# Four graph layers on one core: the third layer's row sums, elu and order rebuilt, and the negated means moved from VectorE to GpSimd

**Profile.** One profiled execution on the slowest core, in us unless ns is written; L12 is line 12 of the kernel. 1 busy time (PEld: TensorE's weight loads), 2 busy tenths in 40 slices (PEclk: granted clock), 3 DMA queues, 4 the chain that ended last, 5 costly groups with the idle time before them and its releaser, 6 DMA issues.

```text
span 848.1 us, 18684 instructions
## 1 busy us (share of the span) xinstructions
PE 758.9 (89%) x6577; PEld 654.0 (77%) x6577; DVE 673.4 (79%) x1330; ACT 522.9 (62%) x806; POOL 592.9 (70%) x464
## 2 busy tenths in 40 slices
PE   5899999999699999999999999998877888878997
PEld 5888888888577777777777777776766777767997
DVE  4777767677888888888988888887788888888994
ACT  3644555444577767677676777676566666555562
POOL 2523232232599899988889998998488888779873
PEclk9999999999999999999999999999999999897999
DMA  6441000000000000000000000000000000001233
GB/s 213 150 142 31 0 0 0 0 0 0 2 2 0 0 0 0 1 0 0 0 0 0 0 0 0 0 0 0 1 1 0 0 0 0 0 1 50 100 124 124
DMA packets 20913, 19.95 MB, mean 24 GB/s; under 512 B 1696, under 2 KB 20768, under 8 KB 20896
## 3 DMA queue, kind: packets, MB, share of 16 engines
q1 hardware_dynamic: 20896, 19.73, 7.1%
HBM read 11.34 MB, written 8.39 MB: 23 GB/s over the span
## 4 chain that ended last, share of the span: by engine, by line
POOL 33%; issue 31%; DVE 17%; PE 12%; ACT 5%; POOLq 1%; DMA 0%; DVEq 0%; SPq 0%; ACTq 0%
POOL pr L1037 7%; PE ps L244 6%; POOL pr L1044 5%; POOL rstd L990 5%; POOL xs L1000 4%; POOL xs L1068 3%; DVE wstage L660 3%; DVE st L544 3%; DVE mx L665 3%; PE ps L511 3%; DVE sums L670 2%; POOL p L1072 2%; POOL e L1076 2%; ACT h_t L813 2%; ACT pr L860 2%
## 5 line engine op out<-in xcount | busy, mean ns | idle before, releaser
L1037 POOL TENSOR_TENSOR pr<-wstage,mx 128x1024 f32<-128x1024 f32 x64 | 121.5, 1898 | 28.5 <-DVE mx L665 28.5
L1044 POOL TENSOR_TENSOR pr<-pr,rinv 128x1024 f32<-128x1024 f32 x64 | 120.7, 1897 | 14.2 <-DVE rinv L675 14.2
L807 ACT ACTIVATE xn<-xs,nmr,rstd 128x256 f32 (+1 forms) x192 | 99.6, 592 | 23.3 <-POOL nmr L992 23.3
L660 DVE TENSOR_TENSOR wstage<-ps,maskb 128x1024 f32<-128x1024 f32 x64 | 78.0, 1219 | 35.4 <-PE ps L353 35.0
L855 ACT ACTIVATE pr_t<-ps 128x512 f32<-128x512 f32 x128 | 72.6, 592 | 45.5 <-PE ps L366 45.5
L860 ACT ACTIVATE pr<-pr 128x1024 f32<-128x1024 f32 x64 | 67.9, 1061 | 41.7 <-POOL pr L1037 41.6
L670 DVE TENSOR_REDUCE sums<-pr 128x8 f32<-128x1024 f32 x64 | 78.0, 1219 | 19.0 <-ACT pr L860 19.0
L544 DVE BATCH_NORM_STATS2 st<-xs 128x6 f32 (+1 forms) x256 | 89.3, 411 | 4.3 <-DMA xs<-in_x_dram 4.3
L366 PE MATMUL ps<-ident,pr 128*128 128x128 f32 x512 | 78.9, 288 | 8.1 <-POOL pr L1044 6.8
L665 DVE TENSOR_REDUCE mx<-wstage 128x8 f32<-128x1024 f32 x64 | 78.1, 1220 | 2.2
L1021 POOL TENSOR_TENSOR rnrm<-nrm,expo 128x4 f32<-128x4 f32 x16 | 31.6, 1973 | 65.2 <-DVE nrm L625 65.2
(11 more groups left out here) (162 smaller groups left out, 2190.1 us busy)
## 6 DMA issues: line engine op xcount, KB each, us to landing
xs<-in_x_dram SPq DMA_DIRECT2D x16, 512.0 KB, 3.5
out_dram<-xs SPq DMA_DIRECT2D x15, 512.0 KB, 2.9
out_dram<-xs SPq DMA_DIRECT2D x2, 256.0 KB, 2.2
wq<-in_L_gnn_Wq_dram SPq DMA_DIRECT2D x1, 256.0 KB, 3.7
wk<-in_L_gnn_Wk_dram SPq DMA_DIRECT2D x1, 256.0 KB, 3.8
wv<-in_L_gnn_Wv_dram SPq DMA_DIRECT2D x1, 256.0 KB, 4.0
w_o<-in_L_gnn_Wo_dram SPq DMA_DIRECT2D x1, 256.0 KB, 5.2
wstage<-in_L_gnn_Wq_dram SPq DMA_DIRECT2D x1, 256.0 KB, 5.4
```

Of the source, the lines that this page charges most:

```text
L660: dve.tensor_tensor(sc[:, b2], ps[:, 0:R, b2 * C * N:(b2 + 1) * C * N].rearrange("p r (f n) -> p r f n", f=C), maskb[:].unsqueeze(1).unsqu ...
L807: i = act.activation(xn[:, b, :], xg(g, b, 1), ACT.Identity, bias=nmr[:, 0, b:b + 1], scale=rstd[:, 0, b:b + 1])
L1037: pool.tensor_tensor(pr[:, half, b2].rearrange("p r f n -> p (r f) n"), sc[:, b2].rearrange("p r f n -> p (r f) n"), bcol(mx[:, b2, :], N) ...
L1044: pool.tensor_tensor(t, t, bcol(rinv[:, b2, :], N), ALU.mult).then_inc(S("prob_ready"), 1)
```

**Old kernel.**

| | before |
|---|---|
| median of 3 runs | 854.42 us (851.6 to 857.23) |
| span of the profiled execution | 848.1 us (its own time was not recorded beside it) |
| busy: PE, DVE, ACT, POOL | 89%, 79%, 62%, 70% |
| mean granted TensorE clock | 0.973 |
| chain that ended last, by engine | POOL 33%, issue 31%, DVE 17%, PE 12%, ACT 5% |
| BATCH_NORM_STATS2, four for each group | 411 ns each on average |

**Computes.**

```python
h = relu(layernorm(x)); x = x + L0(h, adj)     # linear attention, rows divided by their norm
h = relu(layernorm(x)); x = x + L1(h, adj)     # 8-head masked softmax attention
h = relu(layernorm(x)); x = x + L2(h, adj)
h = relu(layernorm(x)); x = x + L3(h, adj)     # norm_adj @ (h @ weight) + bias

def L2(x, W, a, beta, mask):
    h = x @ W
    s1, s2 = h @ a[:F], h @ a[F:]
    e = leaky_relu(s1[:, :, None] + s2[:, None, :], 0.2) * mask
    att = softmax(e, axis=2)
    return elu(att @ h + beta * h)
```

**Change tried.** Two columns are appended to the third layer's weight, W a1 and W a2, so that the projection itself gives s1 and s2 per node; before, both columns held W a1 and s2 came from `sum_rows`. ScalarE copies the two columns, TensorE transposes the s2 column of each graph, broadcast over 128 columns, and ScalarE adds s1 as a bias in four operations. The mask product moves from GpSimd to VectorE. Elu is added to `x` by VectorE in two passes, max(h, 0) + x straight from PSUM in two halves, then min(exp, 1) + x; the relu on ScalarE, the join on VectorE and the add on GpSimd go. The attention of a group comes two rounds after its projection. The order at the layer's beginning and end is new as well: the first groups of the fourth layer are begun between the last ones of the third. The means are negated on GpSimd, in all layers.

```diff
 # setup (DVE)
-            for c in range(C):
-                dve.tensor_copy(w2x[:, c, D:D + 2], w2c[:, c, 0:1].broadcast_to([P, 2]))
-                mine(dve.tensor_scalar(w2rep[:, c, :], ones[:], w2c[:, c, 1:2], None, ALU.mult))
+            mine(dve.tensor_copy(w2x[:, :, D:D + 2], w2c[:]))
             split(w2_hi[:], w2_lo[:], w2x[:])
-            split(s2_hi[:], s2_lo[:], w2rep[:])
 # TensorE
-            def sum_rows(g, first):
...
+            def project2(g, pair):
+                for b in pair:
+                    m = proj_n(ps[:, b, 0:D + 2], (h_hi, h_lo), nodes(b), w2_hi, w2_lo)
+                return m
+            def spread_s2(g):
+                pe.wait_ge(S("s12_ready"), g + 1)
+                if not (isinstance(g, int) and g == 0):
                     pe.wait_ge(S("e_ready"), g)
+                for b in range(GB):
+                    m = pe.transpose(ps[:, 4, nodes(b)], s12[:, b, 1:2].broadcast_to([P, P]), ident[:])
                 m.then_inc(S("s2_done"), 1)
...
+            def attend2(g, slot):
+                pe.wait_ge(S("p2t_ready"), g + 1)
                 for b in range(GB):
                     m = pe.matmul(half_bank(0, b), p2_t[:, b, :], vals[:, slot, b, :], start=True, stop=True)
+                    if b % 2:
+                        m.then_inc(S("att_done"), 1)
+            def l2(g, slot):
+                spread_s2(g - 1)
+                has_p = not (isinstance(g, int) and g == 1)
+                if has_p:
+                    turn_p2(g - 2)
+                turn(g + 2 * G, 5)
+                pe.wait_ge(S("h_ready"), g)
+                if has_p:
+                    attend2(g - 2, slot)
+                pe.wait_ge(hi_ready, g + 2 * G + 1)
+                pe.wait_ge(lo_ready, g + 2 * G + 1)
+                project2(g, (2, 3))
+                if has_p:
+                    pe.wait_ge(S("x1_done"), 2 * g - 3)
+                project2(g, (0,))
+                if has_p:
+                    pe.wait_ge(S("x1_done"), 2 * g - 2)
+                project2(g, (1,)).then_inc(S("h_done"), 1)
...
+            spread_s2(G - 1)
+            turn_p2(G - 2)
             gather(0, 0)
             pe.wait_ge(S("h_ready"), G)
+            attend2(G - 2, 1)
             gather(1, 1)
-            turn_p2(G)
-            attend2(G, 0, True)
-            pe.wait_ge(S("ry_ready"), G)
+            pe.wait_ge(S("x1_done"), 2 * G - 2)
             project3(0, 0)
-            with pe.Fori(0, (G - 2) // 2) as i:
+            turn_p2(G - 1)
+            gather(2, 0)
+            pe.wait_ge(S("fin3"), 1)
+            attend2(G - 1, 0)
+            pe.wait_ge(S("x1_done"), 2 * G)
+            project3(1, 1)
+            gather(3, 1)
+            project3(2, 0)
+            with pe.Fori(1, (G - 2) // 2) as i:
 # VectorE
             def stats(n, g, ready, count):
                 dve.wait_ge(ready, count)
+                if not (isinstance(n, int) and n == 0):
+                    dve.wait_ge(stat_ready, n)
...
-                i.then_inc(S("mv_own"), 1)
-                dve.wait_ge(S("mv_own"), n + 1)
-                dve.tensor_scalar(neg_mean[:], mv[:, :, 0], -1.0, None, ALU.mult).then_inc(stat_ready, 1)
+                i.then_inc(stat_ready, 1)
...
+            def mask_max2(g):
                 dve.wait_ge(S("e_ready"), g + 1)
                 dve.scalar_tensor_tensor(e2[:], e2[:], ALPHA, e2[:], ALU.mult, ALU.max).then_inc(S("lr_ready"), 1)
+                dve.wait_ge(S("lr_ready"), g + 1)
+                dve.tensor_tensor(e2[:], e2[:], bc(adj_n[:], GB), ALU.mult).then_inc(S("masked2"), 1)
                 dve.wait_ge(S("masked2"), g + 1)
                 dve.tensor_reduce(mx2[:], e2[:], AX_X, ALU.max).then_inc(S("max2_ready"), 1)
...
+            def elu_pos(g):
                 for k in range(2):
+                    dve.wait_ge(S("ey_done"), 2 * g + k + 1)
+                    x_half = xg(g, PB * k, PB)
+                    dve.scalar_tensor_tensor(x_half, ps[:, k, :], 0.0, x_half, ALU.max, ALU.add)\
+                       .then_inc(S("x1_done"), 1)
+            def elu_neg(g):
+                dve.wait_ge(S("x1_done"), 2 * g + 2)
+                dve.scalar_tensor_tensor(xg(g), flat(buf_b[:]), 1.0, xg(g), ALU.min, ALU.add)\
+                   .then_inc(S("fin2"), 1)
+            def l2(g, stats_args):
+                has_x = not (isinstance(g, int) and g == 1)
+                if has_x:
+                    elu_pos(g - 2)
+                sum_probs2(g - 1)
+                stats(*stats_args)
+                if has_x:
+                    elu_neg(g - 2)
+                p2t_part(g - 1)
+                mask_max2(g)
+                if not (isinstance(g, int) and g == G - 1):
+                    lo2(g + 1)
 # ScalarE
+            def spread_in(g):
                 act.wait_ge(S("h_done"), g + 1)
+                act.activation(s12[:], ps[:, 0:GB, D:D + 2], ACT.Copy).then_inc(S("s12_ready"), 1)
...
+            def sum_rows(g):
+                act.wait_ge(S("s2_done"), g + 1)
                 if not (isinstance(g, int) and g == 0):
+                    act.wait_ge(S("shifted2"), g)
+                for b in range(GB):
+                    i = act.activation(e2[:, b, :], ps[:, 4, b * N:(b + 1) * N], ACT.Identity, bias=s12[:, b, 0:1])
+                i.then_inc(S("e_ready"), 1)
...
+            def l2(g, slot, last=False):
+                take_h(g - 1, slot)
+                sum_rows(g - 1)
+                hi2(g)
+                exp_out(g - 2)
+                exp_probs2(g - 1)
+                if last:
+                    natural(0, 0)
+                else:
+                    normalise(g + 2 * G + 1, g + 1)
+                spread_in(g)
 # GpSimd
                 pool.tensor_tensor(veps[:], mv[:, :, 1], eps_c[:], ALU.add).then_inc(veps_done, 1)
+                pool.tensor_scalar(neg_mean[:], mv[:, :, 0], -1.0, None, ALU.mult).then_inc(S("neg_done"), 1)
...
-                pool.tensor_tensor(xg(g - 1), elu1[slot], xg(g - 1), ALU.add).then_inc(S("fin2"), 1)
...
-                pool.tensor_tensor(e2[:], e2[:], bc(adj_n[:], GB), ALU.mult).then_inc(S("masked2"), 1)
...
+            with pool.Fori(1, G - 1) as g:
+                rstd_part(g + 2 * G + 2, xn_ready, g + 2 * G + 2)
+                shift2(g)
+                scale2(g)
```

More of the change, by code:

```diff
@@ L126, in four_layer_graph_kernel @@
         o_lo = sb("o_lo", [P, C, PB * N], F32R)
-        s1 = sb("s1", [P, GB])
+        s12 = sb("s12", [P, GB, 2])
         e2 = sb("e2", [P, GB, N])
@@ L131, in four_layer_graph_kernel @@
         p2_t = sb("p2_t", [P, GB, N])
-        elu1 = [pr[:, 0, k].rearrange("p r f n -> p (r f n)") for k in range(2)]
         mx2 = sb("mx2", [P, GB])
@@ L435, in _ @@
                 l1(g, False)
-            def sum_rows(g, first):
-                pe.wait_ge(hi_ready, g + 2 * G + 1)
-                if not first:
-                    pe.wait_ge(S("e_ready"), g)
-                for w in (s2_hi, s2_lo):
-                    for c in range(C):
[L444 to L449, removed]
-                m.then_inc(S("s2_done"), 1)
[L452 to L461, removed]
+            def project2(g, pair):
[5 more added lines that the diff above has]
+                if not (isinstance(g, int) and g == 0):
+                    pe.wait_ge(S("e_ready"), g)
+                for b in range(GB):
+                    m = pe.transpose(ps[:, 4, nodes(b)], s12[:, b, 1:2].broadcast_to([P, P]), ident[:])
+                m.then_inc(S("s2_done"), 1)
             def turn_p2(g):
-                pe.wait_ge(S("p2_ready"), g)
+                pe.wait_ge(S("p2_ready"), g + 1)
                 for b in range(GB):
@@ L468, in turn_p2 @@
                 m.then_inc(S("p2_turned"), 1)
-            def attend2(g, slot, last):
-                pe.wait_ge(S("p2t_ready"), g)
-                pe.wait_ge(S("h_ready"), g if last else g + 1)
+            def attend2(g, slot):
+                pe.wait_ge(S("p2t_ready"), g + 1)
                 for b in range(GB):
                     m = pe.matmul(half_bank(0, b), p2_t[:, b, :], vals[:, slot, b, :], start=True, stop=True)
[L476 to L483, removed]
+                    if b % 2:
[18 more added lines that the diff above has]
+                project2(g, (1,)).then_inc(S("h_done"), 1)
             pe.wait_ge(S("masked"), 2 * NP)
@@ L488, in _ @@
             pe.wait_ge(lo_ready, 2 * G + 1)
-            project2(0, True, True)
+            project2(0, (2, 3, 0, 1)).then_inc(S("h_done"), 1)
             attend(1, NP - 1, True)
-            sum_rows(0, True)
+            spread_s2(0)
             for b2 in range(PB):
@@ L494, in _ @@
             turn(2 * G + 1, 5)
+            pe.wait_ge(S("h_ready"), 1)
+            pe.wait_ge(hi_ready, 2 * G + 2)
+            pe.wait_ge(lo_ready, 2 * G + 2)
+            project2(1, (2, 3, 0, 1)).then_inc(S("h_done"), 1)
             pe.wait_ge(S("fin1"), NP)
[L496 to L501, removed]
+            with pe.Fori(0, (G - 2) // 2) as i:
```

(122 more changed lines are left out.)

13 lines of the change are left out of this document (removed).

**Predicted.** The third layer's period was to fall from 10.35 to 9.75 us, bounded by a serial projection loop and VectorE's work. Saving 9 us there and about 3 us in the tail, it predicted 843 us, between 829 and 858.

**Effect.** Run time went down by 2.9%.

The changed kernel takes 829.53 us (829.22 to 829.58), the kernel before 855.73 us (851.6 to 857.23) in the runs beside it: a ratio of 0.971, 95% interval 0.968 to 0.975. By that ratio it takes 24.6 us less; the two medians lie 26.2 us apart. The profiled executions span 848.1 and 827.8 us, 20.3 us apart; the one before was among the quick ones of its kernel, whose spans ran from 847.9 us at a mean granted TensorE clock of 0.974 to 855.6 us at 0.968.

What follows compares the result with a forecast made beforehand.

Steps and rivals of the forecast that it cites:

- VectorE's slow negation waits out the residual add: Third layer: negating four means per node takes 1.70 us on VectorE, taken to wait for GpSimd's 2.39 us residual add.
- The old loop closes through GpSimd: Third layer: the 10.35 us period runs through GpSimd's mask product, shift, residual add, probability scaling and rstd.
- The new loop at 9.6 us and the period at 9.75: Third layer: projection to next projection 8.9 us, 9.6 with handoffs; period 9.75 us, saving 15 x 0.6 = 9 us.
- six handoffs: In the third layer's new loop: estimated at 0.12 us each, taking 8.9 us to 9.6 us.
- the four row sums: In the third layer's new loop: four small ScalarE operations, estimated at about 1.3 us together.
- two loops that meet in VectorE: Third layer: the 9.6 us serial loop and VectorE's 9.2 us of work meet there, so 9.75 us was expected.
- VectorE's own work: Third layer: VectorE's passes, statistics and reciprocal make 9.2 us a group, leaving it the fuller engine.
- The tail should save 3 us: After the third layer: running the fourth layer's first group ahead should save about 3 us more.
- The negation on GpSimd counts as nothing in the second layer: Second layer: adds about 0.2 us per group on nearly full GpSimd but leaves VectorE's part of that chain; counted as nothing.
- The way to a slower kernel: Third layer: row sums at 0.59 us each, serial: period 10.9 us, time 863 us; slower by over 1% given 0.13.

**Why the prediction was right in kind and less than half in size.**

The forecast was 843 us, 11 us less than before, in a range of 829 to 858; measured were 829.53 us, 24.6 less by the ratio, at the lower end of the range.

**The main cause.** The time fell because the third layer's groups follow one another at 8.80 us in place of 10.35. That is 23.2 us in 15 periods, while the profiled span is 0.5 us longer ahead of the layer and 2.4 us longer behind it. The runs split the 23.2 us. The negation alone, moved in the kernel before, took 7.2 us off the periods and 11 us off the time (ratio 0.987); the mask product moved as well took another 4.8 us off the periods (ratio 0.979); the remaining 11.2 us come with the rest of the change, the rebuilt row sums, the elu and the new order. With the old elu put back into the changed kernel the periods took 132.3 us in place of 132.0, so the two-pass elu gives nothing in the loop there, and the row sums with the order are left. How these two share the 11.2 us is not shown: a piece of the order alone, in the kernel before with the two moves, gave nothing, and s1 added by VectorE in the changed kernel cost 15.8 us. The parts do not add up either way round: put back into the changed kernel, negation and mask product cost 6.5 and 4.6 us.

**VectorE's slow negation waits out the residual add: right.** In the kernel before it ended within 0.02 us of GpSimd's add and took 1.70 us; in the changed kernel with the negation back on VectorE and no such add, it took 0.17 us in the third layer. In the 15 periods that cost 1.4 us. What the prediction left out was a price of its own for it; it went into the sum only as work taken off VectorE.

**The old loop closes through GpSimd: half right.** The path went through the GpSimd operations named, but what made it long was holds: the negation behind the add, the scaling behind VectorE's join (1.96 us for 1.04 us of work), and, once the first was gone, rounds in which TensorE's clock fell. With the negation alone moved, rounds of 9.65 us alternated with rounds of 10.74, in which the attention matmuls ran at a granted clock of about 0.5 and took up to 3.7 us for 2.0. With the mask product moved too, the clock was 1.00 from 620 to 720 us and nearly all rounds 9.6 us. By then the scaling's hold no longer set the round: with it gone too, by a piece of the new order, the 15 periods took 143.3 us for 143.2. The prediction did not speak of the clock, and what brings it down was not found.

**The new loop at 9.6 us and the period at 9.75: mis-sized, and the step that failed.** The forecast added up a loop from one group's projection to the next one's: two copies, row sums, mask passes, low part, 24 matmuls, and six handoffs between engines. The loop was named rightly; in the changed kernel the rounds take 8.82 and 9.06 us in turn. Of its terms, matmuls, low part, values' copy and mask passes came as said; the four row sums took 1.13 us for an estimated 1.3, and for the six handoffs, given 0.72 us, 0.13 to 0.37 us are left (0.18 + 1.03 + 1.13 + 2.06 + 1.22 + 3.07 = 8.69 us without them). The further 0.15 us for two loops that meet in VectorE was not there: VectorE is busy for 97.0 of the 100 us from 620 on, and the period is 8.8 us all the same. These 0.95 us a period, 14 us in 15, are the miss of the sum. VectorE's own work was put too high as well, at 9.2 us a group, above the measured period: that sum takes each operation at its recorded length, but records of neighbours overlap. The low part starts 0.61 us after the row maximum (670.95 and 670.34 us), whose record is 0.69 us long.

**The tail should save 3 us: wrong sign.** From the last leaky relu to the end the changed kernel takes 96.8 us, the one before 94.4. That is 2.4 us lost where 3 were to be saved; its reason was not tried.

**The negation on GpSimd counts as nothing in the second layer: nearly.** With it alone the part ahead of the third layer is 2.0 us shorter (596.5 for 598.5), though GpSimd has an operation of 0.22 us more for each group.

**The way to a slower kernel,** four row sums at 0.59 us each in series, did not come about: the four take 1.13 us together. (Its period, 9.75 + 4 x 0.59 - 1.3, comes to 10.8 us and the time to about 861, where the forecast has 10.9 and 863.)

**What to carry to other kernels.**

A small operation with a long duration is worth a look at what runs beside it on the other engine: 0.17 us of work on VectorE cost the old kernel 11 us, and moving that one operation gave nearly half of the gain of the whole change. Where several loops have nearly the same length, a part taken back tells its worth only beside the others; one should measure it both in the old kernel and in the new. After an edit that shifts waits, look at TensorE's granted clock round by round: here a round won or lost a microsecond by it.

**What the runs showed of the hardware that was not expected.**

VectorE's operations are not all held by a GpSimd add. In the kernel before with the negation moved, the row reduction of 128x512 that starts at 679.41 us (0.69 us) and the reciprocal of 128x4 behind it at 680.13 (0.18 us) ran at their usual length inside GpSimd's add (678.00 to 680.39); only the `tensor_scalar` of 128x4 waited in such a place, 1.70 us for 0.17. The other way round, GpSimd's first step of the standard deviation, 128x4 elements, takes 1.09 us in the changed kernel where it is issued behind VectorE's pass over two SBUF tensors, and 0.20 us elsewhere:

```profile
L1046 POOL TENSOR_TENSOR veps<-mv,eps_c x11: 1086/1087/1089, 622.4 to 711.9; 128x4 f32<-128x4 f32 x11
```

TensorE's clock can change from round to round of one loop. In the kernel before with the negation moved, rounds at a granted clock of about 0.5 alternated with rounds at the full one. The idle time just ahead does not tell which it will be: after waits of 0.97 and 0.86 us the attention matmuls took 1.99 us at 633.51 us and 3.68 us at 663.55.
